# v's 1x1 convolution moved ahead of q's depthwise taps, and one more of v's taps computed off TensorE

## The chip, the cores and the metric

The kernel runs on the eight cores of one Trainium2 chip. Each core takes one image of 128 channels and 16x16 pixels and all the weights, and works alone; no data passes between cores. A core has a matrix engine (TensorE, PE in the rows), a vector engine (VectorE, DVE), an activation engine (ScalarE, ACT), a third elementwise engine (GpSimd, POOL) and a queue that starts transfers (SyncE, SP). Each engine takes its own instructions in the order in which they are written, and semaphores make one engine wait for another.

The metric is the device time of one execution, in microseconds (us): that of the slowest of the eight cores. A change counts as faster or slower here if it is over 1%, some 0.7 us, since that is about what a measurement of this kernel can tell from no change.

## The reference, cut to what matters

A group norm feeds a layer norm over channels, three 1x1 convolutions with a 3x3 depthwise convolution behind each, and a linear attention. After it come a local attention block and a mixture of eight experts, which the change does not touch.

```python
def dwconv3x3(x, w):      # each channel with its own 3x3 kernel: nine taps
    ...
fm = chan_layernorm(fmap, g)
q = dwconv3x3(conv1x1(fm, wq1), wq_dw)
k = dwconv3x3(conv1x1(fm, wk1), wk_dw)
v = dwconv3x3(conv1x1(fm, wv1), wv_dw)
q, k, v = map(split_heads, (q, k, v))        # 8 heads of 16 channels
q = jax.nn.softmax(q, axis=-1) * scale       # over a head's 16 channels
k = jax.nn.softmax(k, axis=-2)               # over the 256 pixels
ctx = jnp.einsum('bnd,bne->bde', k, v)
out = jnp.einsum('bnd,bde->bne', q, ctx)
out = jax.nn.silu(out)
return conv1x1(out, w_out)
```

## The kernel before

Everything is in float32, and a float32 matmul is issued as two passes, so that the trace counts two instructions for each. All tiles have 128 partitions. `bank[0]` to `bank[7]` are the accumulator banks, and `P[i]` is the first 256 columns of bank i.

The part of the program that the change touches runs from the 1x1 convolutions to the context matmul:

- **TensorE.** The 1x1 convolutions of q and k go to `P[5]` and `P[6]` (lines 460, 461). Then come q's depthwise taps, as matmuls with diagonal weights (`depthwise`, line 468): nine taps on two halves of the pixels, 18 matmuls, in three groups by the column of the tap (`SIDES`: center, left, right). Behind the first group stands v's 1x1 convolution into `P[7]` (line 477). Behind q's last tap come v's taps for the center and left columns, 12 matmuls into `P[2]`. Then TensorE turns `ek` (line 420), adds `v_part` into `P[2]` (line 487), turns `qn` (line 420), does one matmul on X (line 494) and the context matmul (line 498), which needs `ekT` and `vT`, two copies that ScalarE makes.
- **VectorE.** It writes q's scaled image (line 988) and k's (`kpad`, line 990), then computes k's nine taps by itself except for one (`key_tap`, lines 996 to 1005: the even taps add up in `P[1]`, the odd ones in `P[4]`). Between taps 4 and 5 it writes v's scaled image (`v_side[1]`, line 1012), which waits for v's 1x1 convolution. Then it adds k's two sums (line 1017), takes q's maximum over each head (line 1019, waits for q's last tap), k's maximum (1021), and subtracts q's (1023). Two of v's three right-column taps (`value_tap`, line 1027) and the rest of q's softmax (1032 to 1037) follow.
- **ScalarE.** It copies v's image into two side images, shifted by a pixel (lines 780, 781), makes the first of v's right-column taps in `P[7]` (line 791), rounds three blocks of expert weights (line 758), and waits for VectorE's subtraction. Then come the exponentials of q (794) and k (796), two more blocks of weights (758), and the copies `ekT` (799) and `vT` (801).

All of this order is written by hand; each engine's instructions are in the order in which they stand in the code. The names in the rows are the tiles', with the numbers left out.

Of the kernel before, what the change touches and what calls it, by code (L numbers as in the profile page):

```python
# [9 lines left out]
ALU = mybir.AluOpType  # L10
ACT = mybir.ActivationFunctionType
AX = mybir.AxisListType
# [27 lines left out]
TAPS = 9  # L40
# [51 lines left out]
def hybrid_kernel(nc, x_d, const_d, rows_d, taps_d, conv_d, attn_d, bv_d, gate_b_d, expert_d, comb_d, out_d):  # L92
    with ExitStack() as ctx:
        def sb(name, *shape, dtype=F32, stack=ctx):
            return stack.enter_context(nc.sbuf_tensor(name, list(shape), dtype))
# [4 lines left out]
        def sems(names):  # L100
            return [sem(n) for n in names.split()]
# [5 lines left out]
        P = [b[:, 0:PIX] for b in bank]  # L107
# [54 lines left out]
        xc, sq, rstd = (sb(n, C, PIX) for n in ("xc", "sq", "rstd"))  # L162
        qn, qc, vT, ek, ekT, silu = (
            sb(n, C, PIX) for n in ("qn", "qc", "vT", "ek", "ekT", "silu"))
        qmax, qsum, qrec = (sb(n, C, TILES * H) for n in ("qmax", "qsum", "qrec"))
        negkmax, ksum, krec = (sb(n, C, 1) for n in ("negkmax", "ksum", "krec"))
# [30 lines left out]
        with ExitStack() as convs:  # L197
# [3 lines left out]
            k_acc, k, v_part = (sb(n, C, PIX, stack=convs) for n in ("k_acc", "k", "v_part"))  # L201
            first_w = sb("first_w", C, 3 * C, stack=convs)
# [26 lines left out]
        q_first, k_first, v_first, q_side_ready, kpad_ready, v_side_ready, kt_even, kt_odd, k_ready = sems(  # L229
            "q_first k_first v_first q_side_ready kpad_ready v_side_ready kt_even kt_odd k_ready")  # L230
        qT_ready, qmax_ready, qd_ready, eq_ready = sems("qT_ready qmax_ready qd_ready eq_ready")
        q_norm, qn_ready, qc_ready, qc_copied, kmax_ready, ek_ready, ekT_ready, ekT_copied = sems(
            "q_norm qn_ready qc_ready qc_copied kmax_ready ek_ready ekT_ready ekT_copied")
# [34 lines left out]
        def made_before(pieces, e, f):  # L268

            return sum(len(pieces(i)) for i in range(e)) + sum(last <= f for _, last in pieces(e))  # L270
# [6 lines left out]
        def tile(t, k):  # L277
            return t[:, k * C:(k + 1) * C]
# [9 lines left out]
        def side_image(t, first=0, last=HW):  # L288

            return t[:, 1 + HW:1 + (PADW - 1) * HW].rearrange("p (y x) -> p y x", y=HW)[:, :, first:last]  # L290

        def neighbours(t, x, y, half):

            at = 1 + (y + half * HALF) * HW + x - 1
            return t[:, at:at + C]

        VALUE_TAPS = (2, 5, 8)

        def value_weight(i):
            return v_taps[:, VALUE_TAPS[i]:VALUE_TAPS[i] + 1]  # L300

        def value_image(i):

            y, x = divmod(VALUE_TAPS[i], 3)
            at = y * HW + x
            return v_side[x][:, at:at + PIX]
# [10 lines left out]
        def pixels(ap):  # L317
            return ap.rearrange("p (y x) -> p y x", y=HW)

        def heads(ap):  # L320
            return ap.rearrange("p (m d) -> p m d", d=D)

        def per_head(t):
            return t[:, :].unsqueeze(2).broadcast_to([C, TILES * H, D])
# [90 lines left out]
        def _(pe):  # L415
            mm, transpose = nc.tensor.matmul, nc.tensor.transpose

            def turn(dst, src, count, first=0):
                for k in range(count):
                    t = transpose(dst[:, k * C:(k + 1) * C], tile(src, first + k), ident)  # L420
                return t
# [37 lines left out]
            pe.wait_ge(xc_rest, 1)  # L459
            mm(P[5], tile(first_w, 0), xc[:, :], start=True, stop=True).then_inc(q_first, 1)  # L460
            mm(P[6], tile(first_w, 1), xc[:, :], start=True, stop=True).then_inc(k_first, 1)  # L461

            def depthwise(m, out, sides, n):

                x = SIDES[n]
                for half in range(2):
                    for y in range(3):
                        t = mm(tile(out, half), neighbours(sides[x], x, y, half), tile(diag[m], 3 * n + y),  # L468
                               start=(n == 0 and half == 0 and y == 0), stop=(m == 0 and n == 2 and y == 2), skip_group_check=True)
                return t  # L470

            for n in range(3):
                pe.wait_ge(diag_made, n + 1)
                pe.wait_ge(q_side_ready, n + 1)
                t = depthwise(0, P[0], q_side, n)
                if n == 0:
                    mm(P[7], tile(first_w, 2), xc[:, :], start=True, stop=True).then_inc(v_first, 1)
            t.then_inc(qT_ready, 1)
            for n in range(2):
                pe.wait_ge(diag_made, 3 + n + 1)  # L480
                pe.wait_ge(v_side_ready, n + 1)
                depthwise(1, P[2], v_side, n)
            pe.wait_ge(ek_ready, 1)
            turn(bank[4], ek, TILES).then_inc(ekT_ready, 1)
            pe.wait_ge(vt_part, len(VALUE_TAPS))
            for k in range(TILES):
                t = mm(tile(P[2], k), tile(v_part, k), ident, start=False, stop=True, skip_group_check=True)
# [9 lines left out]
            for k in range(TILES):  # L497
                t = mm(bank[6][:, 0:C], tile(ekT, k), tile(vT, k), start=(k == 0), stop=(k == TILES - 1))
# [63 lines left out]
            for k in range(TILES):  # L562
                t = mm(bank[7][:, k * C:(k + 1) * C], tile(hn, k), av_w, start=False, stop=True, skip_group_check=True)
# [7 lines left out]
            for k in range(TILES):  # L571
                t = mm(bank[7][:, 0:C], tile(avn, k), tile(pwT, k), start=(k == 0), stop=(k == TILES - 1))
# [61 lines left out]
            def hidden_pass(e, f, a, b):  # L634
                return mm(P[f], tile(w_split[e][0][a], f), hs_split[b][:, :], start=(a, b) == PASSES[0], stop=(a, b) == PASSES[-1])  # L635
# [67 lines left out]
            for f in range(FT):  # L703
                for a, b in PASSES[2 if f < FT - 1 else 0:]:
                    t = hidden_pass(0, f, a, b)
# [3 lines left out]
            for k in range(TILES):  # L709
                t = mm(bank[6][:, k * NE:(k + 1) * NE], tile(hs, k), gate_w, start=True, stop=True)  # L710
# [247 lines left out]
        def _(dve):  # L958
            V = nc.vector
# [33 lines left out]
            def key_tap(t):  # L993
                w, src = k_taps[:, t:t + 1], shifted(kpad, t)
                if t == 0:
                    V.tensor_scalar(pixels(P[1]), src, w, None, ALU.mult).then_inc(kt_even, 1)
                elif t == TAPS - 2:
                    dve.wait_ge(kt_odd, (t - 1) // 2)
                    V.scalar_tensor_tensor(pixels(k_acc[:, :]), src, w, pixels(P[4]), ALU.mult, ALU.add).then_inc(kt_odd, 1)
                elif t % 2:  # L1000
                    dve.wait_ge(kt_odd, (t - 1) // 2)
                    V.scalar_tensor_tensor(pixels(P[4]), src, w, pixels(P[4]), ALU.mult, ALU.add).then_inc(kt_odd, 1)
                else:
                    dve.wait_ge(kt_even, t // 2)
                    V.scalar_tensor_tensor(pixels(P[1]), src, w, pixels(P[1]), ALU.mult, ALU.add).then_inc(kt_even, 1)

            dve.wait_ge(kpad_ready, 1)
            dve.wait_ge(taps_in, 16)
            for t in (0, 2, 3, 4):
                key_tap(t)  # L1010
            dve.wait_ge(v_first, 1)
            V.tensor_tensor(side_image(v_side[1]), pixels(P[7]), pixels(rstd[:, :]), ALU.mult).then_inc(v_side_ready, 1)
            for t in range(5, TAPS):
                key_tap(t)
            dve.wait_ge(kt_odd, TAPS // 2)
            dve.wait_ge(kt_even, TAPS // 2 + 1)
            V.tensor_tensor(k[:, :], P[1], k_acc[:, :], ALU.add).then_inc(k_ready, 1)
            dve.wait_ge(qT_ready, 1)
            V.tensor_reduce(qmax[:, :], heads(P[0]), AX.X, ALU.max).then_inc(qmax_ready, 1)
            dve.wait_ge(k_ready, 1)  # L1020
            V.tensor_reduce(negkmax[:, :], k[:, :], AX.X, ALU.max, negate=True).then_inc(kmax_ready, 1)
            dve.wait_ge(qmax_ready, 1)
            V.tensor_tensor(heads(P[0]), heads(P[0]), per_head(qmax), ALU.subtract).then_inc(qd_ready, 1)
            def value_tap(i):

                dve.wait_ge(vt_part, i)
                V.scalar_tensor_tensor(v_part[:, :] if i == len(VALUE_TAPS) - 1 else P[7], value_image(i), value_weight(i), P[7],
                                       ALU.mult, ALU.add).then_inc(vt_part, 1)

            value_tap(1)  # L1030
            dve.wait_ge(eq_ready, 1)
            V.tensor_reduce(qsum[:, :], heads(P[0]), AX.X, ALU.add).then_inc(q_norm, 1)
            dve.wait_ge(q_norm, 1)
            V.reciprocal(qrec[:, :], qsum[:, :]).then_inc(q_norm, 1)
            value_tap(2)
            dve.wait_ge(q_norm, 2)
            V.tensor_tensor(heads(qn[:, :]), heads(P[0]), per_head(qrec), ALU.mult).then_inc(qn_ready, 1)
            dve.wait_ge(ek_ready, 1)
# [228 lines left out]
```

## Time and profile before

| | before |
|---|---|
| time, median of 3 runs | 71.55 us (71.32 to 72.09) |
| time of the profiled execution | 71.57 us |
| span of its slowest core (core 5) | 69.9 us |
| spans of the other cores | 67.4 to 69.3 us |
| TensorE busy | 62.9 us, 90% of the span |
| VectorE, ScalarE, GpSimd busy | 43.5, 44.8, 39.2 us |

A core's span goes from its first to its last instruction; the time of the execution holds 1.7 us more around the span of the slowest core. A row of the timeline gives the start, the duration, the engine, the line, the operation and the tiles (out <- in), and in brackets how long the engine sat idle before it and what ended that. Instructions overlap: the next of an engine can start before the last one's recorded end. The chain of waits follows the work that ended last, back from the end.

### The profile page before, as it was taken

The page shows a single profiled execution, that of the slowest core. Times are in us where ns is not written, and L with a number is a line of the kernel's source. Part 1 is how long each engine was busy: PE and PEld are TensorE (multiplying, and loading weights), DVE is VectorE, ACT ScalarE, POOL GpSimd, SP SyncE. Part 2 cuts the span into 40 slices and gives each one's busy share as a digit, 9 for nine tenths or more (in the row PEclk, how much of TensorE's full clock was granted, in tenths as well). Part 3 has the DMA queues.
Part 4 walks back from the last instruction along what each step waited for, and adds up shares of the span by engine and source line. Part 5 has one row for each costly group of instructions (what it writes and reads, how often), then busy time and mean ns, then how long its engine had stood idle before and what let it go on. Part 6 is the DMA issues. An engine that isn't in the chain of part 4 may idle for free.

```text
span 69.9 us, 1750 instructions; the slowest of 8 cores (67.4 to 69.9 us)
## 1 busy us (share of the span) xinstructions
PE 62.9 (90%) x630; PEld 56.2 (80%) x630; DVE 43.5 (62%) x123; ACT 44.8 (64%) x108; POOL 39.2 (56%) x60
## 2 busy tenths in 40 slices
PE   5979899999999799998997959999999999999910
PEld 5959595999998556776996739999999999999900
DVE  2034234968964274857658037897598589999850
ACT  2402359929699876444869587988795968767000
POOL 3904999999999945199940770037600045649100
PEclk9999999999999999999999999999999999999999
DMA  0797999999970000000000000000002960000002
GB/s 0 221 165 185 330 293 292 303 330 337 332 285 14 0 0 0 5 14 0 0 0 9 0 0 0 0 0 9 0 5 67 315 222 11 0 0 0 0 0 75
DMA packets 2780, 6.67 MB, mean 96 GB/s; under 512 B 450, under 2 KB 979, under 8 KB 2772
## 3 DMA queue, kind: packets, MB, share of 16 engines
q1 hardware_dynamic: 2480, 6.42, 29.6%
q10 hardware_dynamic: 292, 0.15, 0.7%
q8 instruction: 5, 0.08, 0.5%
q14 instruction: 3, 0.02, 0.1%
HBM read 6.43 MB, written 0.14 MB: 94 GB/s over the span
## 4 chain that ended last, share of the span: by engine, by line
PE 77%; DVE 6%; ACT 6%; DMA 5%; issue 2%; DVEq 0%; ACTq 0%
PE bank L635 17%; PE bank L666 15%; PE bank L468 11%; DMA X<-in_x 5%; PE bank L581 1%; PE bank L420 1%; PE bank L460 1%; PE bank L690 1%; PE bank L461 1%; PE bank L450 1%; PE bank L454 1%; PE bank L629 1%; PE bank L622 1%; PE bank L522 1%; PE bank L519 1%
## 5 line engine op out<-in xcount | busy, mean ns | idle before, releaser
L910 POOL TENSOR_TENSOR w_split_lo<-expert,w_split_hi 128x512 fp32r<-128x512 f32 x13 | 16.2, 1268 | 4.2 <-ACT w_split_hi L758 4.2
L870 ACT ACTIVATE hid<-bank,expert 128x256 f32<-128x256 f32 x32 | 13.5, 474 | 4.0 <-PE bank L635 3.2
L1163 DVE TENSOR_TENSOR hid_split_lo<-hid,hid_split_hi 128x512 fp32r<-128x512 f32 (+1 forms) x17 | 11.5, 693 | 0.2
L954 POOL TENSOR_TENSOR X<-X,prod_y 128x256 f32<-128x256 f32 x6 | 5.4, 904 | 9.0 <-DVE prod_y L1170 8.6
L635 PE MATMUL bank<-hs_split_hi,w_split_hi 128*128 128x256 f32 x32 | 9.2, 290 | 0.8 <-DVE hs_split_hi L1138 0.8
L635 PE MATMUL bank<-hs_split_hi,w_split_lo 128*128 128x256 f32 x32 | 9.0, 283 | 0.0
L635 PE MATMUL bank<-hs_split_lo,w_split_hi 128*128 128x256 f32 x32 | 8.8, 285 | 0.0
L666 PE MATMUL bank<-hid_split_lo,w_split_hi 128*128 128x256 f32 x28 | 8.1, 291 | 0.0
L666 PE MATMUL bank<-hid_split_hi,w_split_hi 128*128 128x256 f32 x28 | 8.1, 289 | 0.0
L666 PE MATMUL bank<-hid_split_hi,w_split_lo 128*128 128x256 f32 x28 | 7.9, 283 | 0.0
L758 ACT ACTIVATE w_split_hi<-expert 128x512 fp32r<-128x512 f32 x13 | 7.7, 619 | 0.0
L635 PEld LDWEIGHTS bank<-hs_split_hi,w_split_hi 128*128 128x128 f32 x32 | 6.0, 189 | 1.1 <-POOL w_split_lo L910 1.1
L635 PEld LDWEIGHTS bank<-hs_split_hi,w_split_lo 128*128 128x128 f32 x32 | 6.0, 189 | 0.0
L635 PEld LDWEIGHTS bank<-hs_split_lo,w_split_hi 128*128 128x128 f32 x32 | 5.9, 189 | 0.0
L872 ACT ACTIVATE hid_split_hi<-bank,expert 128x256 fp32r<-128x256 f32 x12 | 5.8, 484 | 0.0
L468 PEld LDWEIGHTS bank<-diag,q_side 128*128 128x128 f32 x36 | 5.2, 228 | 0.7 <-POOL diag L901 0.7
L666 PEld LDWEIGHTS bank<-hid_split_hi,w_split_hi 128*128 128x128 f32 x28 | 5.3, 188 | 0.2 <-issue 0.2
L666 PEld LDWEIGHTS bank<-hid_split_lo,w_split_hi 128*128 128x128 f32 x28 | 5.3, 188 | 0.2
L1154 DVE CAST hid_split_hi<-hid 128x512 fp32r<-128x512 f32 (+1 forms) x11 | 4.4, 398 | 1.6 <-ACT hid L870 1.6
L468 PE MATMUL bank<-diag,q_side 128*128 128x128 f32 x36 | 5.4, 313 | 0.0
L666 PEld LDWEIGHTS bank<-hid_split_hi,w_split_lo 128*128 128x128 f32 x28 | 5.3, 189 | 0.0
L434 PE MATMUL bank<-const-float32-0.0 128*128 128x256 f32 x17 | 4.3, 437 | 0.8 <-PEq L1260 0.8
(262 smaller groups left out, 145.3 us busy)
## 6 DMA issues: line engine op xcount, KB each, us to landing
expert<-in_expert SPq DMA_DIRECT2D x8, 514.5 KB, 11.9
share<-comb_rows SPq DMA_DIRECT2D x4, 256.0 KB, 3.6
con<-in_const SPq DMA_DIRECT2D x1, 342.0 KB, 9.6
attn_w<-in_attn SPq DMA_DIRECT2D x1, 324.0 KB, 8.7
conv_w<-in_conv SPq DMA_DIRECT2D x1, 199.0 KB, 3.3
taps_w<-in_taps ACTq DMA_DIRECT2D x1, 137.0 KB, 3.4
X<-in_x SPq DMA_DIRECT2D x1, 128.0 KB, 3.2
out<-X SPq DMA_DIRECT2D x1, 128.0 KB, 1.7
```

The costliest lines, as they stand in the source:

```text
L420: t = transpose(dst[:, k * C:(k + 1) * C], tile(src, first + k), ident)
L434: mm(P[i], zero.broadcast_to([C, C]), zero.broadcast_to([C, PIX]), start=True, stop=True)
L468: t = mm(tile(out, half), neighbours(sides[x], x, y, half), tile(diag[m], 3 * n + y), start=(n == 0 and half == 0 and y == 0), stop=(m == ...
L635: return mm(P[f], tile(w_split[e][0][a], f), hs_split[b][:, :], start=(a, b) == PASSES[0], stop=(a, b) == PASSES[-1])
L666: t = mm(P[FT + e % Y_BANKS], tile(w_split[e][1][a], f), hid_split[e % 2][b][:, f * PIX:(f + 1) * PIX], start=(f == 0 and (a, b) == PASSES ...
L758: S(w_split[e][layer][0][:, :], raw_weight(e, layer), ACT.Copy).then_inc(w_hi, 1)
L870: S(hid[e % 2][:, pixel], P[f], ACT.Gelu, bias=b1(e, f)).then_inc(gelu_done, 1)
L872: S(hid_split[e % 2][0][:, pixel], P[f], ACT.Gelu, bias=b1(e, f)).then_inc(gelu_hi, 1)
L910: G.tensor_tensor(w_split[e][layer][1][:, :], raw_weight(e, layer), w_split[e][layer][0][:, :].bitcast(F32), ALU.subtract).then_inc(w_read ...
L954: G.tensor_tensor(X2[:, :], X2[:, :], prod_y[e % Y_BANKS][:, :], ALU.add).then_inc(added, 1)
L1154: V.tensor_copy(hid_split[e % 2][0][:, part], hid[e % 2][:, part]).then_inc(hid_hi, 1)
L1163: V.tensor_tensor(low, hid[e % 2][:, part], high.bitcast(F32), ALU.subtract).then_inc(hid_lo, 1)
```

## The change

v's 1x1 convolution goes directly behind k's on TensorE. VectorE writes v's image two taps of k earlier. One more of v's taps, number 6 (left column, bottom row), is taken from TensorE (2 of v's 12 tap matmuls) and done on VectorE; of the now three taps on VectorE two stand in front of q's maximum and one behind the subtraction.

```diff
-        VALUE_TAPS = (2, 5, 8)
+        VALUE_TAPS = (2, 5, 8, 6)
...
             mm(P[6], tile(first_w, 1), xc[:, :], start=True, stop=True).then_inc(k_first, 1)
+            mm(P[7], tile(first_w, 2), xc[:, :], start=True, stop=True).then_inc(v_first, 1)
...
-                    for y in range(3):
+                    for y in range(3 if (m, n) != (1, 1) else 2):
...
-                if n == 0:
-                    mm(P[7], tile(first_w, 2), xc[:, :], start=True, stop=True).then_inc(v_first, 1)
...
-            for t in (0, 2, 3, 4):
+            for t in (0, 2):
                 key_tap(t)
             dve.wait_ge(v_first, 1)
             V.tensor_tensor(side_image(v_side[1]), pixels(P[7]), pixels(rstd[:, :]), ALU.mult).then_inc(v_side_ready, 1)
-            for t in range(5, TAPS):
+            for t in range(3, TAPS):
                 key_tap(t)
...
+            value_tap(1)
+            value_tap(2)
             dve.wait_ge(qT_ready, 1)
             V.tensor_reduce(qmax[:, :], heads(P[0]), AX.X, ALU.max).then_inc(qmax_ready, 1)
...
-            value_tap(1)
+            value_tap(3)
             dve.wait_ge(eq_ready, 1)
...
-            value_tap(2)
             dve.wait_ge(q_norm, 2)
```

On TensorE, from q's 1x1 convolution (`first_w` are the three 1x1 weights, `diag` the diagonal tap weights) to the context matmul, the order before was:

```order
L460 MATMUL bank<-xc,first_w 128x256
L461 MATMUL bank<-xc,first_w 128x256
L468 MATMUL bank<-diag,q_side 128x128 x6
L477 MATMUL bank<-xc,first_w 128x256
L468 MATMUL bank<-diag,q_side 128x128 x12
L468 MATMUL bank<-diag,v_side 128x128 x12
L420 MATMUL bank<-ident,ek 128x128 x2
L487 MATMUL bank<-ident,v_part 128x128 x2
```

and it is now:

```order
L460 MATMUL bank<-xc,first_w 128x256
L461 MATMUL bank<-xc,first_w 128x256
L462 MATMUL bank<-xc,first_w 128x256
L469 MATMUL bank<-diag,q_side 128x128 x18
L469 MATMUL bank<-diag,v_side 128x128 x10
L420 MATMUL bank<-ident,ek 128x128 x2
L486 MATMUL bank<-ident,v_part 128x128 x2
```

The third 1x1 convolution has moved in front of all of q's taps, and v's taps have gone from 12 matmuls to 10.

On VectorE, from k's last taps to the sum of q's softmax, the order before was:

```order
L1005 SCALAR_TENSOR_TENSOR bank<-kpad,taps_w,bank 128x256
L1017 TENSOR_TENSOR k<-bank,k_acc 128x256
L1019 TENSOR_REDUCE qmax<-bank 128x16
L1021 TENSOR_REDUCE negkmax<-k 128x1
L1023 TENSOR_TENSOR bank<-bank,qmax 128x256
L1027 SCALAR_TENSOR_TENSOR bank<-v_side,conv_w,bank 128x256
L1032 TENSOR_REDUCE qsum<-bank 128x16
```

and it is now:

```order
L1004 SCALAR_TENSOR_TENSOR bank<-kpad,taps_w,bank 128x256
L1016 TENSOR_TENSOR k<-bank,k_acc 128x256
L1021 SCALAR_TENSOR_TENSOR bank<-v_side,conv_w,bank 128x256 x2
L1027 TENSOR_REDUCE qmax<-bank 128x16
L1029 TENSOR_REDUCE negkmax<-k 128x1
L1031 TENSOR_TENSOR bank<-bank,qmax 128x256
L1021 SCALAR_TENSOR_TENSOR v_part<-v_side,conv_w,bank 128x256
L1034 TENSOR_REDUCE qsum<-bank 128x16
```

Two of v's taps now stand between k's sum and q's maximum, and v's last tap stands where the first of VectorE's two stood. ScalarE's and GpSimd's orders are as before.

## Rows read from the trace of the kernel before

**Rows 1.** The page: the profiled execution and its slowest core.
```profile
span 69.9 us, 1750 instructions; the slowest of 8 cores (67.4 to 69.9 us)
```

**Rows 2.** Span and granted TensorE clock of three of the cores.
```profile
core 3: 68.6 us, clock 0.975
...
core 5: 69.9 us, clock 1.000
core 6: 69.3 us, clock 1.000
```

**Rows 3.** Chain of waits, core 5: start, duration, engine, tile, line.
```profile
10.92 0.85 PE bank L461 x2
...
14.27 0.43 PE bank L477 x2
14.71 5.36 PE bank L468 x48
```

**Rows 4.** Timeline of TensorE, core 5: start, duration, engine, line, operation, tiles.
```profile
10.72 1.06 PE L461 MATMUL bank<-xc,first_w 128*128 128x256 f32 x2
11.76 2.51 PE L468 MATMUL bank<-diag,q_side 128*128 128x128 f32 x12
14.11 0.60 PE L477 MATMUL bank<-xc,first_w 128*128 128x256 f32 x2
14.54 2.84 PE L468 MATMUL bank<-diag,q_side 128*128 128x128 f32 x24
17.22 2.84 PE L468 MATMUL bank<-diag,v_side 128*128 128x128 f32 x24
...
20.79 0.60 PE L494 MATMUL bank<-X,center 128*128 128x256 f32 x2
21.22 0.69 PE L498 MATMUL bank<-vT,ekT 128*128 128x128 f32 x4
```

**Rows 5.** Timeline of TensorE's weight loads, core 5: those of the context matmul.
```profile
21.20 0.52 PEld L498 LDWEIGHTS bank<-vT,ekT 128*128 128x128 f32 x4 [0.22 <-ACT vT L801]
```

**Rows 6.** Timeline of VectorE, core 5, from k's first tap to q's maximum.
```profile
12.27 0.49 DVE L996 TENSOR_SCALAR bank<-kpad,taps_w 128x256 f32<-128x256 f32 x1
12.80 0.49 DVE L1005 SCALAR_TENSOR_TENSOR bank<-kpad,taps_w,bank 128x256 f32<-128x256 f32 x1
13.20 0.48 DVE L1002 SCALAR_TENSOR_TENSOR bank<-kpad,taps_w,bank 128x256 f32<-128x256 f32 x1
...
14.74 0.43 DVE L1012 TENSOR_TENSOR v_side<-bank,rstd 128x256 f32<-128x256 f32 x1 [0.67 <-PE bank L477]
15.09 0.48 DVE L1002 SCALAR_TENSOR_TENSOR bank<-kpad,taps_w,bank 128x256 f32<-128x256 f32 x1
...
16.84 0.42 DVE L1017 TENSOR_TENSOR k<-bank,k_acc 128x256 f32<-128x256 f32 x1
17.42 0.42 DVE L1019 TENSOR_REDUCE qmax<-bank 128x16 f32<-128x256 f32 x1 [0.15 <-PE bank L468]
```

**Rows 7.** Timeline of ScalarE, core 5, from q's exponential to the copy of v.
```profile
18.55 0.37 ACT L794 ACTIVATE bank<-bank 128x256 f32<-128x256 f32 x1 [0.54 <-DVE bank L1023]
...
20.36 0.37 ACT L799 ACTIVATE ekT<-bank 128x256 f32<-128x256 f32 x1
20.77 0.38 ACT L801 ACTIVATE vT<-bank 128x256 f32<-128x256 f32 x1
```

**Rows 8.** Timeline of VectorE, core 3: first tap, k's sum, q's maximum.
```profile
11.29 0.49 DVE L996 TENSOR_SCALAR bank<-kpad,taps_w 128x256 f32<-128x256 f32 x1
...
15.08 0.42 DVE L1017 TENSOR_TENSOR k<-bank,k_acc 128x256 f32<-128x256 f32 x1
15.65 0.42 DVE L1019 TENSOR_REDUCE qmax<-bank 128x16 f32<-128x256 f32 x1
```

**Rows 9.** Timeline of VectorE, core 6: first tap and q's maximum.
```profile
11.67 0.49 DVE L996 TENSOR_SCALAR bank<-kpad,taps_w 128x256 f32<-128x256 f32 x1
...
16.57 0.42 DVE L1019 TENSOR_REDUCE qmax<-bank 128x16 f32<-128x256 f32 x1
```

More of the change, by code:

```diff
@@ L1017, in _, with value_tap @@
             V.tensor_tensor(k[:, :], P[1], k_acc[:, :], ALU.add).then_inc(k_ready, 1)
+            def value_tap(i):
+                dve.wait_ge(vt_part, i)
+                V.scalar_tensor_tensor(v_part[:, :] if i == len(VALUE_TAPS) - 1 else P[7], value_image(i), value_weight(i), P[7],
+                                       ALU.mult, ALU.add).then_inc(vt_part, 1)
+            value_tap(1)
+            value_tap(2)
             dve.wait_ge(qT_ready, 1)
@@ L1023, in _ @@
             V.tensor_tensor(heads(P[0]), heads(P[0]), per_head(qmax), ALU.subtract).then_inc(qd_ready, 1)
[L1024 to L1028, printed above, removed]
-            value_tap(1)
+            value_tap(3)
             dve.wait_ge(eq_ready, 1)
```

## The prediction

> **What bounds the kernel now.** I read the spans of the cores first, since the metric is the slowest one. In the profiled execution that is core 5, with 69.9 us of the 71.57 us [rows 1, 2]; the next is core 6, 0.6 us behind. The sum below is made for core 5 against 71.57 us, which is 0.02 us over the median of the three runs, so that the two can be taken as one.
>
> The chain of waits came next. Around the change it runs along TensorE: v's 1x1 convolution takes 0.43 us in it, and q's and v's taps behind that 5.36 us [rows 3]. Read alone, this says that whatever TensorE is spared here is won.
>
> The weight loads say otherwise. The context matmul's first load was free to start when the one before it was done, but sat idle for 0.22 us until ScalarE's copy `vT` arrived, and started at 21.20 [rows 5]. TensorE's matmul on X began its two passes at 20.79 and the context matmul followed at 21.22, without a gap [rows 4]. So two strings arrive within hundredths of a microsecond of each other: TensorE's, and ScalarE's, which copies `ekT` at 20.36 and `vT` at 20.77, with no idle mark on either [rows 7]. ScalarE's string is therefore followed further back. It last sat idle ahead of q's exponential, for 0.54 us, waiting for VectorE's subtraction [rows 7]. That subtraction stands behind q's maximum, and the maximum waited 0.15 us for q's last tap [rows 6]. So what sets the end of this stage is when q's maximum starts (17.42). From there to the context matmul it is 21.20 - 17.42 = 3.78 us, along VectorE and ScalarE.
>
> One more thing is to be seen in the early part. The two passes of k's 1x1 convolution take 0.85 us in the chain, those of v's, of the same size, 0.43 [rows 3]. TensorE was at the lower of its two clock levels (1.2 GHz) at first and at the upper one (2.4 GHz) from somewhere in q's first taps on; the granted clock of core 5, 1.000 as a mean [rows 2], does not show this, the spacing does. Ahead of the rise TensorE had its matmuls nearly back to back.
>
> **The change, part by part.**
>
> *v's 1x1 convolution moved ahead.* k's began at 10.72 [rows 4], and with 0.85 us for a pair at the lower level TensorE was free at 11.57. q's taps began at 11.76, since q's image came late: 0.19 us of idle time. The moved convolution takes 11.57 to 12.42, again 0.85 us, and q's taps start at 12.42 instead of 11.76. At the upper level a tap pass takes (17.22 - 14.54) / 24 = 0.112 us [rows 4], at the lower twice that. The first 12 passes took 14.11 - 11.76 = 2.35 us; twelve at the upper level would take 1.34, so 1.01 / 0.112 = 9 passes ran at the lower level and the clock rose at about 11.76 + 9 x 0.223 = 13.77. If it rises then again, (13.77 - 12.42) / 0.223 = 6 of q's 36 passes run before the rise and 30 after it, and q's last tap is through at 13.77 + 30 x 0.112 = 17.12, against 17.22. The idle 0.19 us is filled at half speed and gives 0.10. The maximum could start 0.20 us behind that, as before (17.42 against 17.22): at 17.32.
>
> *Two tap matmuls fewer on TensorE.* Four passes of 0.112 us, 0.45 us. They stand behind q's taps, on TensorE's string, and v's taps then end at about 17.12 + 20 x 0.112 = 19.35. The rest of the string up to the context matmul follows some 0.5 us earlier than before, and waits there for `vT`. ScalarE takes `ekT` only when it has rounded its two blocks of weights, at 20.36, and there has been no wait ahead of that copy. So I cost the 0.45 us at nothing: what hides it is ScalarE's string, of 3.78 us from the maximum. With that cover gone it would be worth all of its 0.45 us.
>
> *VectorE ahead of the maximum.* This is where the change adds a wait: the maximum is queued behind two taps of v, and ScalarE's string stands behind the maximum. v's image now comes behind two of k's taps. Its input is there at about 12.42 + 0.2, and VectorE reaches it at 13.20, so that its idle time of 0.67 us goes [rows 6]. Without that wait, the nine taps and images from k's first tap to its sum are seen on core 3: 15.08 - 11.29 = 3.79 us [rows 8]. On core 5 the sum of k then starts at 12.27 + 3.79 = 16.06. The trace has no v tap behind a sum, but it has a tap behind an elementwise product of the same size, 0.35 us after that one's start (14.74 to 15.09). Then comes the second v tap, which needs the first: 0.53 us, as between k's first and second even tap (12.27 to 12.80). Then the maximum, which doesn't need the tap: 0.40 us (12.80 to 13.20) [rows 6]. So VectorE reaches the maximum at 16.06 + 0.35 + 0.53 + 0.40 = 17.34. Bounds: at least 0.40 for the dependent tap, which gives 17.21, less than TensorE's 17.32; at most 0.58 for the first v tap (16.84 to 17.42, which holds a wait), which gives 17.57. I take 17.34, from the nearest rows. Against 17.42 that is 0.08 us earlier, within -0.10 and +0.15.
>
> Here a page speaks against the change. The Trainium skill, "VectorE: DVE Perf Modes", section "The DRAIN you can't avoid", says that the next VectorE operation does not start before the pipe of the last has emptied. By that rule each of the twelve steps from k's first tap to the maximum would cost its whole recorded duration. The trace does not agree: taps that don't need each other start 0.40 us apart although each lasts 0.48 or 0.49 [rows 6].
>
> *VectorE behind the maximum.* The third v tap takes the place of the second and, like it, lies beside ScalarE's exponential; one tap between the reciprocal and q's product goes. Both feed TensorE's string alone, which waits anyway. Nothing is late there.
>
> *ScalarE.* Its side images of v and the next three weight blocks come earlier; the 0.54 us of idle time ahead of q's exponential grows. That is worth nothing, since the exponential waits for VectorE.
>
> **Sum.** 0.00 for the two matmuls, 0.08 less for the start of the maximum, everything behind the context matmul unchanged: 71.57 - 0.08 = 71.49, said as 71.5 us. On the other cores the same VectorE string is later than their maximum was: 11.67 + 5.07 = 16.74 against 16.57 on core 6, 0.17 us more [rows 9], and 16.36 against 15.65 on core 3, 0.71 us more [rows 8]. Their spans would be 69.5 and 69.3 us, still under core 5's 69.8.
>
> **The rivals.**
>
> *VectorE's queue ahead of the maximum becomes the bound on the slowest core (slower).* From k's first tap to the maximum it takes 5.07 us, whatever TensorE does. The change costs time on a core as soon as the maximum stood less than 5.07 us behind the first tap before: 5.15 on core 5, 4.90 on core 6, 4.36 on core 3. What shortens it is an earlier rise of TensorE's clock. If the slowest core of an execution is like core 6 the time is 71.57 + 0.17 = 71.74, if like core 3, 72.28. For it: two of the three cores read here are so. Against it: a late rise is one of the things that make a core the slowest, as on core 5. Chance 0.22, of which 0.06 for over 1%.
>
> *TensorE's string was the one that counted (faster).* Then its 0.45 and 0.10 us come through: 71.57 - 0.55 = 71.02. For it: the chain of waits, and matmuls without a gap up to 21.22. Against it: the load that ScalarE released at 21.20, and ScalarE's unbroken string behind the maximum. Chance 0.08; it is still within 1%.
>
> *VectorE runs each operation to its end (slower).* Two times 0.49, the image's 0.43, six taps of 0.48, the sum's 0.42 and two v taps of 0.48 make 5.67 us, the maximum at 17.94, 0.52 later: 72.09. The rows exclude it for k's taps; chance 0.02.
>
> *The clock's rise moves (either sign).* Another order ahead of the rise may shift it. Sooner helps little, as VectorE holds the maximum; if it comes one microsecond later, 4.5 passes more run at the lower level, 0.5 us: 72.0. Chance 0.06.
>
> **How the numbers follow.** The first case, that nothing to speak of changes, has 0.62. Faster by over 1% (under 70.84): 0.03, since no term reaches it. Slower by over 1%: 0.07, from the first rival's end and the clock. The rest, 0.90, is the same. The range takes the unknown spacing (-0.10, +0.15) and the spread of the runs shown (71.32 to 72.09): 71.1 to 72.1. It holds the first case, most of the first rival, and the third and fourth; the second falls just outside.
>
> **What would show it.** Right: q's maximum 5.0 to 5.2 us behind k's first tap on every core, with no wait on TensorE; the context matmul about 3.78 us behind the maximum, its load or its matmul with an idle time of some 0.3 us that ScalarE's `vT` ends; v's image without a wait; the cores' spans closer together. Wrong: the maximum waiting for TensorE's last q tap on most cores, or the context matmul less than 3.5 us behind the maximum (then ScalarE's string was not fixed), or a slowest core whose maximum came over 0.5 us later than its TensorE string allowed.

## The result, and the profile after

The changed kernel takes 72.02 us (median of 12 executions, 71.52 to 72.64), the kernel before 71.66 us beside it (12 executions). The ratio is 1.0077, with a 95% interval of 1.0044 to 1.011. That is slower by 0.36 us by the medians and by some 0.55 us by the ratio, where I had forecast 0.08 us less. (Ratios, here and below, compare executions in the chip's faster state alone, while medians take all.) The profiled execution took 71.99 us.

Its page, and the spans of four of its cores:

```profile
span 70.2 us, 1743 instructions; the slowest of 8 cores (68.1 to 70.2 us)
```

```profile
core 3: 68.7 us, clock 0.975
core 4: 69.6 us, clock 1.000
...
core 6: 69.6 us, clock 0.974
core 7: 70.2 us, clock 1.000
```

The slowest core is 0.3 us later than in [rows 1], and the fastest 0.7 us (67.4 to 68.1): the spans lie closer together, as forecast.

The timeline of VectorE on core 7, around the change (start, duration, engine, line, operation, tiles, idle time before):

```profile
11.73 0.49 DVE L995 TENSOR_SCALAR bank<-kpad,taps_w 128x256 f32<-128x256 f32 x1
12.25 0.49 DVE L1004 SCALAR_TENSOR_TENSOR bank<-kpad,taps_w,bank 128x256 f32<-128x256 f32 x1
12.65 0.42 DVE L1011 TENSOR_TENSOR v_side<-bank,rstd 128x256 f32<-128x256 f32 x1
...
15.52 0.42 DVE L1016 TENSOR_TENSOR k<-bank,k_acc 128x256 f32<-128x256 f32 x1
15.87 1.00 DVE L1021 SCALAR_TENSOR_TENSOR bank<-v_side,conv_w,bank 128x256 f32<-128x256 f32 x2
16.78 0.42 DVE L1027 TENSOR_REDUCE qmax<-bank 128x16 f32<-128x256 f32 x1
...
21.25 0.35 DVE L1046 SCALAR_TENSOR_TENSOR context<-bank,krec,con 128x128 f32<-128x128 f32 x1 [0.83 <-PE bank L497]
```

v's image no longer waits (0.67 us in [rows 6]). From k's first tap to q's maximum it is 16.78 - 11.73 = 5.05 us, and 5.05 or 5.06 us on each of the eight cores; before, it was 4.36 us on core 3 [rows 8], 4.90 on core 6 [rows 9] and 5.15 on core 5 [rows 6].

ScalarE and the weight loads of the context matmul, core 7:

```profile
19.71 0.37 ACT L798 ACTIVATE ekT<-bank 128x256 f32<-128x256 f32 x1
19.97 0.38 ACT L800 ACTIVATE vT<-bank 128x256 f32<-128x256 f32 x1
```

```profile
20.40 0.52 PEld L497 LDWEIGHTS bank<-vT,ekT 128*128 128x128 f32 x4 [0.41 <-ACT vT L800]
```

`vT` now starts 0.26 us behind `ekT`; in [rows 7] it was 0.41. From the maximum to the context matmul's load it is 20.40 - 16.78 = 3.62 us, not 3.78. So at the context product core 7 (21.25) is 0.80 us ahead of where the slowest core of before stood (22.05 on core 5). Of this lead 0.54 us was there at k's first tap already (11.73 against 12.27), and 0.26 us comes from the stage. The loss must lie behind it. It does: `combT` is the table of the experts' shares, which SyncE writes to memory and reads back spread over all partitions as `share` (four transfers), and `prod_y` is VectorE's first weighing of an expert by its share. First core 7 of the changed kernel, then core 5 of the kernel before, VectorE's timeline:

```profile
50.00 0.28 DVE L1215 COPY combT<-bank 16x128 f32<-16x128 f32 x1 [0.50 <-PE bank L724]
...
56.92 0.48 DVE L1171 SCALAR_TENSOR_TENSOR prod_y<-bank,expert,share 128x256 f32<-128x256 f32 x1 [1.72 <-DMA share<-comb_rows]
```

```profile
22.05 0.35 DVE L1045 SCALAR_TENSOR_TENSOR context<-bank,krec,con 128x128 f32<-128x128 f32 x1 [0.64 <-PE bank L498]
...
50.80 0.28 DVE L1214 COPY combT<-bank 16x128 f32<-16x128 f32 x1 [0.48 <-PE bank L725]
...
55.93 0.48 DVE L1170 SCALAR_TENSOR_TENSOR prod_y<-bank,expert,share 128x256 f32<-128x256 f32 x1
```

At `combT` the lead is still 0.80 us. At the weighing it has turned into a lag of 0.99, because VectorE waited 1.72 us for the shares; on core 5 of before it waited for nothing. From `combT` to the end core 7 takes 70.2 - 50.0 = 20.2 us; on cores without such a wait it is 19.0 to 19.1, in both kernels. So the wait of 1.72 us costs this core some 1.1 us; without it core 4, at 69.6 us with no such wait, would be about the slowest. The DMA issues (last number: median us from issue to landing) of the same two cores, after and before:

```profile
share<-comb_rows SPq DMA_DIRECT2D x4, 256.0 KB, 5.9
```

```profile
share<-comb_rows SPq DMA_DIRECT2D x4, 256.0 KB, 3.6
```

The kernel before has such waits too, of 0.25 to 1.06 us on five cores of its profile (the changed kernel: 0.20 to 1.72 us, on five as well), but there they stood on cores that had time to spare.

### The profile page after: what moved, and what is told of

Same layout as the page of the kernel before. It is cut to its first block, busy times and chain, and to the rows that moved or that the text cites. A ratio compares the mean times of both kernels' runs of the same rounds, so it can differ in the third digit from the quotient of the medians.

```text
span 70.2 us, 1743 instructions; the slowest of 8 cores (68.1 to 70.2 us)
## 1 busy us (share of the span) xinstructions
PE 63.2 (90%) x626; PEld 56.1 (80%) x626; DVE 44.1 (63%) x124; ACT 44.6 (64%) x108; POOL 39.0 (56%) x60
## 4 chain that ended last, share of the span: by engine, by line
PE 65%; DVE 19%; ACT 7%; issue 5%; DVEq 0%; ACTq 0%
PE bank L634 15%; PE bank L665 14%; PE bank L434 5%; DVE prod_y L1171 3%; DVE bank L1004 2%; PE bank L420 2%; DVE bank L1021 1%; PE bank L580 1%; PE bank L460 1%; PE bank L461 1%; PE bank L454 1%; PE bank L450 1%; DVE hid_split_lo L1164 1%; DVE X L1232 1%; DVE bank L1001 1%
## 5 line engine op out<-in xcount | busy, mean ns | idle before, releaser
L1171 DVE SCALAR_TENSOR_TENSOR prod_y<-bank,expert,share 128x256 f32<-128x256 f32 x8 | 3.8, 476 | 1.7 <-DMA share<-comb_rows 1.7
```

Of the source, the lines that this page charges most:

```text
L1171: V.scalar_tensor_tensor(prod_y[e % Y_BANKS][:, :], P[FT + e % Y_BANKS], b2(e), share[:, e * PIX:(e + 1) * PIX], ALU.add, ALU.mult).then_i ...
```

## The experiments

Three theories. **A:** VectorE's longer string ahead of the maximum holds back the slowest core by itself (my first rival). **B:** the change brings the faster cores to nearly the time of the slower ones, their share transfers come together and land late, and VectorE waits for them on a slow core. **C:** a fall of TensorE's clock that the traces show between 27 and 33 us on some cores meets slow cores more often.

**Shares taken early, in both kernels.** The four transfers are replaced by others of the same size, long before they are needed. These bring other numbers: the real shares are left out, and the time alone is of use.

```diff
+            sp.wait_ge(x1_ready, 2)
+            for k in range(NE // 2):
+                sp.dma_start(share[:, 2 * k * PIX:2 * (k + 1) * PIX], expert_d[k][:, 0:2 * PIX]).then_inc(share_in[k], 16)
             sp.wait_ge(combT_copied, 1)
...
-            for k in range(NE // 2):
-                sp.dma_start(share[...], comb_d[2 * k:2 * (k + 1)]...partition_broadcast(C)).then_inc(share_in[k], 16)
```

> The changed kernel, but the four share transfers (256 KB each, at about 52 us) are replaced by transfers of the same size from the first experts' weights at about 28 us, so VectorE never waits for them in the expert stage; the experts are then weighted with wrong numbers, and the rest is computed as before. Theory A (the loss is VectorE's longer queue ahead of q's maximum, on whichever core is slowest): the loss of about 0.8% stays, ratio to e2 about 1.005 to 1.010. Theory B (the stage itself is no slower on the late cores, but the cores now come closer together, their share transfers overlap, and VectorE waits for them on some core): ratio to e2 at most 1.000, some 0.998, since on late cores the stage from k's first tap to the context matmul is 0.2 us shorter.

> The kernel before, with the same replacement of the four share transfers (wrong weights of the experts, nothing else changed). In the profiled execution of the kernel before, the slowest core did not wait for its share. Theory A: 1.00 of the kernel before. Theory B: 0.995 to 1.00, since in some executions of the kernel before, too, the slowest core is one that waits for its share.

Measured: 0.9988 (0.9939 to 1.0038) for the changed kernel, 0.9990 (0.9947 to 1.0034) for the one before. With no wait for shares the two are alike, as B says; with six executions each the intervals are nearly as wide as the effect. In the profiled execution of the changed kernel (72.57 us) the slowest core, core 2, has no wait for shares but the fall of the clock that C names.

**One tap in front of the maximum instead of two**, and, as another kernel, **each weighing one step later**, so that the shares have more time.

```diff
             value_tap(1)
-            value_tap(2)
             dve.wait_ge(qT_ready, 1)
...
-            value_tap(3)
+            value_tap(2)
...
             V.reciprocal(qrec[:, :], qsum[:, :]).then_inc(q_norm, 1)
+            value_tap(3)
```

```diff
-            WEIGHED_AFTER = {(4, 0): (0,), (4, 1): (1,), (5, 0): (2,), (5, 1): (3,), (6, 0): (4,), (6, 1): (5,)}
+            WEIGHED_AFTER = {(4, 1): (0,), (5, 0): (1,), (5, 1): (2,), (6, 0): (3,), (6, 1): (4, 5)}
```

> The changed kernel with one of v's taps ahead of q's maximum instead of two (the second behind the subtraction, the third between the reciprocal and q's product). VectorE then reaches the maximum 4.54 us behind k's first tap instead of 5.07. Theory A: the loss goes; cores that TensorE doesn't hold gain 0.5 us against the changed kernel, ratio 0.995 to 1.000 of the kernel before. Theory B: the early cores are ahead of the late ones again by some 0.5 us, so fewer waits for the share: ratio also about 1.00, but with the stage on late cores (TensorE-bound) no faster than in the changed kernel.

> The changed kernel; VectorE weights the output of each expert one step later in its order (the first one behind the low parts of expert 4's second half instead of its first half, and so on), so that a share that lands late holds up less. Same result. Theory A: no change against the changed kernel, ratio 1.008 of the kernel before. Theory B: 0.3 to 0.6 us less than the changed kernel, ratio 0.999 to 1.004 of the kernel before.

Measured: 1.0003 (0.9942 to 1.0063) with one tap in front, too wide to tell; the maximum comes at 4.53 us on cores whose clock rises early and 4.73 to 5.04 on the others, and the context product 4.62 us behind it. 1.0013 (0.9968 to 1.0059) with the later weighing, whose profile has no wait for shares on any core. That points to B again, though the interval reaches nearly to the changed kernel's 1.0077.

**The clock's fall.** The granted clock in windows (columns: window, its length, TensorE's busy time and matmuls, clock, DMA share, GB/s) of core 0 in the kernel before with early shares:

```profile
28.00:29.00 1.00, 1.00 (x4) 0.50 0.79 166
29.00:30.00 1.00, 1.00 (x5) 0.50 0.77 266
30.00:31.00 1.00, 1.00 (x58) 0.50 0.08 31
```

VectorE's timeline on that core, then on core 1 of the same execution, which had no such fall, from the context product to the first operation of the experts:

```profile
19.91 0.35 DVE L1044 SCALAR_TENSOR_TENSOR context<-bank,krec,con 128x128 f32<-128x128 f32 x1 [0.64 <-PE bank L497]
...
40.36 0.42 DVE L1137 TENSOR_TENSOR hs_split_hi<-bank,rstd 128x256 fp32r<-128x256 f32 x1 [2.96 <-ACT rstd L750]
...
20.26 0.35 DVE L1044 SCALAR_TENSOR_TENSOR context<-bank,krec,con 128x128 f32<-128x128 f32 x1 [0.64 <-PE bank L497]
...
39.56 0.42 DVE L1137 TENSOR_TENSOR hs_split_hi<-bank,rstd 128x256 fp32r<-128x256 f32 x1 [2.96 <-ACT rstd L750]
```

With some 3 us of it at the lower level (1.2 GHz) the stage takes 20.45 us, all at the upper one (2.4 GHz) 19.30: the fall costs 1.15 us. TensorE is recorded busy ahead of the fall, but some of its matmuls there have one row (`minus_pad` and a row of ones, each against `bv`). TensorE's timeline, core 0:

```profile
24.38 0.71 PE L502 MATMUL bank<-bv,minus_pad 1*128 1x128 f32 x4
25.45 0.71 PE L533 MATMUL bank<-bv,ones 1*128 1x128 f32 x4
```

Two kernels hold these in 128 rows, 127 of them zero; a third puts four matmuls of zeros into TensorE's waits.

```diff
-        minus_pad = sb("minus_pad", 1, NG * C)
-        bv = sb("bv", 1, C)
+        minus_pad = sb("minus_pad", C, NG * C)
+        bv = sb("bv", C, C)
...
-                mm(bank[7][:, k * C:(k + 1) * C], ones[0:1, :], bv[:, :], ...)
+                mm(bank[7][:, k * C:(k + 1) * C], ones[:, :], bv[:, :], ...)
```

> The changed kernel with the two one-row operands of the attention block's bias matmuls (12 instructions between 26 and 28 us) held in 128 rows, 127 of them zero; same result, same number and size of instructions. Two VectorE memsets at the very start, before x has landed. Theory C: what makes executions of the changed kernel slow is a fall of TensorE's clock to its lower level at about 28 to 32 us on some cores, which costs that core 1.15 us (19.30 to 20.44 us from the context product to the expert stage); seen on 2 of 8 cores in each of the three profiles of the changed kernel's variants so far that had one. If it falls because one-row matmuls leave TensorE too little active, no core of the profile shows it here, and the time is 0.3 to 0.6 us under the changed kernel's: ratio 0.997 to 1.003 of the kernel before. Theory B (waits for the share) and theory A (VectorE's queue): no change, ratio about 1.007.

> The kernel before with the same full rows. Theory C: in the kernel before the fall meets early cores, which are not the slowest, so the time hardly moves: ratio 0.995 to 1.000 of the kernel before, and no core with the fall at 28 to 32 us in the profile. Theories A and B: ratio 1.00.

> The changed kernel with four more matmuls on zeros (0.2 us each) in places where TensorE waits: two ahead of the silu's, one ahead of the keys' projection, one ahead of the masks. Theory C, if idle time brings the fall: no core with the fall, ratio 0.997 to 1.003. If the fillers don't fit into the waits, up to 0.4 us more on every core: ratio 1.007 to 1.013. Theories A and B: ratio 1.007 or a little more.

Measured: full rows give 0.9998 (0.9968 to 1.0029) for the changed kernel and 0.9935 (0.9902 to 0.9968) for the one before; the fillers give 1.0027 (0.9996 to 1.0057). No theory had expected a ratio as low as 0.9935. In the profiles of full rows no core falls at that place, and the stage is shorter even so; core 1 of the kernel before in full rows, 19.07 us:

```profile
22.23 0.35 DVE L1049 SCALAR_TENSOR_TENSOR context<-bank,krec,con 128x128 f32<-128x128 f32 x1 [0.64 <-PE bank L499]
...
41.30 0.42 DVE L1142 TENSOR_TENSOR hs_split_hi<-bank,rstd 128x256 fp32r<-128x256 f32 x1 [2.96 <-ACT rstd L753]
```

But both kernels gain: 0.9998 / 0.9935 = 1.0063 is left between them, against 1.0077. So C costs time in either kernel and doesn't explain all of their difference.

It may explain a part. In all three profiles of the changed kernel's variants so far (early shares, one tap in front, later weighing) the slowest core has the fall; it shows a mean granted clock of 0.972 to 0.974 and a span of 70.6 to 70.9 us. The changed kernel as it is has a slowest core like that (0.974 or 0.975, 70.3 to 70.6 us) in four of the ten executions behind its ratio; the other six take 71.67 us in mean. Of the 31 executions of the kernel before that were measured beside the full rows, four have one, and the others take 71.57 us. The fillers point the same way: they leave the shares as they are, and with no fall in the profile the changed kernel goes from 1.0077 to 1.0027, though the stage is 0.1 us longer (19.40). How much of the first 1.0077 is the fall's and how much the shares' is not settled by this.

The changed kernel in full rows still waits for its shares, here on core 3, its slowest (VectorE's timeline):

```profile
56.44 0.48 DVE L1175 SCALAR_TENSOR_TENSOR prod_y<-bank,expert,share 128x256 f32<-128x256 f32 x1 [1.12 <-DMA share<-comb_rows]
```

**The moved convolution alone**, with v's image two taps earlier, and nothing else of the change.

```diff
             mm(P[6], tile(first_w, 1), xc[:, :], start=True, stop=True).then_inc(k_first, 1)
+            mm(P[7], tile(first_w, 2), xc[:, :], start=True, stop=True).then_inc(v_first, 1)
...
-            for t in (0, 2, 3, 4):
+            for t in (0, 2):
```

> One part alone: the kernel before with v's 1x1 convolution behind k's and v's image two taps earlier; three of v's taps off TensorE, both of VectorE's behind the maximum, as before. The maximum then stands 4.2 to 5.05 us behind k's first tap, wherever TensorE's last q tap lets it, and never later than before; from the maximum to the context product 4.63 us as before. Theory A: ratio 0.994 to 0.999 of the kernel before. Theory C: the same on most executions, with falls on early cores only, as in the kernel before. If the moved convolution itself does the harm: 1.005 or more.

Measured: 0.9992 (0.9955 to 1.0029), the context product 4.63 us behind the maximum. This part neither costs nor gains by its ratio; what costs lies, by subtraction, in the taps. Its profile shows that a late share on the slowest core doesn't need the taps: core 6, the slowest at 70.2 us, waits as long for them as cores of the changed kernel.

```profile
56.87 0.48 DVE L1169 SCALAR_TENSOR_TENSOR prod_y<-bank,expert,share 128x256 f32<-128x256 f32 x1 [1.41 <-DMA share<-comb_rows]
```

**Both causes out of the way.** Full rows with early shares, and full rows with the later weighing, each in both kernels, in one series with the kernel before:

> The changed kernel with its one-row matmuls in full rows (so that the clock does not fall at 28 to 32 us, as in f1) and with the share transfers replaced by early ones of the same size, issued at about 28 us (the experts are then weighted with wrong numbers; the load and the work of every engine stay). Neither a clock fall nor a wait for the shares can then add to a core. What is left between this kernel and g2 is VectorE's longer string ahead of q's maximum alone. Theory A (that string makes the slowest core later): 0.3 us above g2, as f1 was above f2 (71.59 against 71.25), ratio to the kernel before about 0.995. Theory B (the cores come closer together and their share transfers collide): within 0.1 us of g2, ratio about 0.990.

> The kernel before with the same two edits as g1 (the experts are weighted with wrong numbers here too). f2 had 0.9935 with the real share transfers, and in the profile before the slowest core had no wait for them, so taking them away should give little: both theories expect 0.988 to 0.993. The difference g1 - g2 is what counts: 0.3 us by A, under 0.1 us by B.

> The kernel before with full rows, and each expert's weighing on VectorE moved one step later, so that it does not wait for the shares as often. A complete kernel. If waits for the shares still cost the kernel before something: below f2's 0.9935, about 0.990; if not, 0.9935 again, or somewhat more if the later weighing moves work to the end.

> The changed kernel with full rows and the later weighing. A complete kernel. Theory B: the collisions no longer hold VectorE, so it comes from f1's 0.9998 to within 0.1 us of g3. Theory A: it stays 0.3 us above g3, about 0.995 to 0.998.

| time relative to the kernel before | changed | before |
|---|---|---|
| as it is | 1.0077 (1.0044 to 1.011) | 1 |
| full rows | 0.9998 (0.9968 to 1.0029) | 0.9935 (0.9902 to 0.9968) |
| early shares | 0.9988 (0.9939 to 1.0038) | 0.9990 (0.9947 to 1.0034) |
| full rows, early shares | 0.9953 (0.9922 to 0.9983) | 0.9962 (0.9922 to 1.0001) |
| full rows, later weighing | 0.9971 (0.9941 to 1.0002) | 0.9964 (0.9927 to 1.0001) |

With the shares as they come, the changed kernel is 0.6 to 0.8% behind; with early shares or the later weighing the ratios of the two are within 0.1%, three times over, each with an interval of 0.3 to 0.5% to either side. In microseconds, full rows with early shares take 71.10 (changed) and 71.25 (before), with the later weighing 71.38 and 71.22. A asked for 0.3 us in both pairs: the first speaks against it, while the second, at 0.16 us, lies halfway. (The later weighing doesn't take every wait away: two cores of the kernel before still wait 0.31 and 0.42 us in its profile.) The kernel before did not do as expected: early shares were to give 0.988 to 0.993 and give 0.9962, and the later weighing gives 0.9964, both above the 0.9935 of full rows alone. If that 0.9935 was low by chance, the difference in full rows is about half as large (0.9998 against some 0.996). One row of the changed kernel with both edits, core 3 (its slowest): the first weighing comes without an idle mark, 5.11 us behind `combT` (50.23), as on core 5 of before (55.93 - 50.80 = 5.13), not 6.92 as on core 7 above.

```profile
55.34 0.48 DVE L1175 SCALAR_TENSOR_TENSOR prod_y<-bank,expert,share 128x256 f32<-128x256 f32 x1
```

**Which part makes the shares late?** Two taps in front of the maximum without the fourth tap (and the same with early shares); and the fourth tap kept, but no tap in front. All in full rows and with v's convolution moved. The first, against the kernel before, with the lines of the moved convolution left out:

```diff
+            value_tap(1)
+            value_tap(2)
             dve.wait_ge(qT_ready, 1)
...
-            value_tap(1)
             dve.wait_ge(eq_ready, 1)
...
-            value_tap(2)
             dve.wait_ge(q_norm, 2)
```

The second, against the changed kernel in full rows:

```diff
-            value_tap(1)
-            value_tap(2)
             dve.wait_ge(qT_ready, 1)
...
-            value_tap(3)
+            value_tap(1)
...
             V.reciprocal(qrec[:, :], qsum[:, :]).then_inc(q_norm, 1)
+            value_tap(2)
...
             V.tensor_tensor(heads(qn[:, :]), heads(P[0]), per_head(qrec), ALU.mult).then_inc(qn_ready, 1)
+            value_tap(3)
```

> The kernel before in full rows, with v's 1x1 convolution and image moved ahead as in the change and both of VectorE's two v taps in front of q's maximum, but without the fourth tap: TensorE keeps its 12 matmuls for v. If the two taps in front are what costs (they hold the maximum at about 5.05 us behind k's first tap on every core, so that early cores come later and the share transfers are late more often): like the changed kernel in full rows (f1, 0.9998), at any rate 0.2 to 0.4 us above f2 (0.9935). If the fourth tap is what costs: like f2, 0.9935.

> h1 with the share transfers replaced by early ones of the same size (the experts are weighted with wrong numbers). If late shares are the way by which the two taps in front cost, this falls to g1 and g2 (0.9953 and 0.9962) or within 0.1 us of them, 0.2 us or more below h1; if the taps cost by themselves on the slowest core, it stays within 0.1 us of h1.

> The changed kernel in full rows with its fourth tap kept off TensorE, but with none of v's taps in front of q's maximum: one behind the subtraction, one behind the reciprocal, one behind q's product. The maximum then comes as TensorE allows, 4.2 to 5.2 us behind k's first tap. If the taps in front are what costs: f2's 0.9935, and up to 0.16 us less (0.991) if the shorter TensorE string is worth something here too; v's sum may come late instead, by about 0.4 us between the maximum and the context product, since VectorE makes its last tap only behind q's product, and then about 0.998. If the fourth tap costs: f1's 0.9998.

Measured: 0.9992 (0.9946 to 1.0038) for two taps in front, 0.9962 (0.9918 to 1.0007) with early shares as well, and 1.0092 (1.0051 to 1.0132) with none in front. The first two order as B has it, but at 71.38 and 71.33 us with these intervals they don't settle it: two taps in front may carry all of the loss or a part. By the medians the second is only 0.05 us below the first, where its expectation asked for 0.2 if late shares are the way. The third does not answer the question: v's sum comes late, as its expectation feared. VectorE makes v's last tap behind q's product, TensorE's add waits 0.84 us for it, and ScalarE's copy waits for the add. ScalarE's timeline, core 5:

```profile
19.45 0.37 ACT L800 ACTIVATE ekT<-bank 128x256 f32<-128x256 f32 x1
20.59 0.39 ACT L802 ACTIVATE vT<-bank 128x256 f32<-128x256 f32 x1 [0.77 <-PE bank L487]
```

The context product comes 5.35 us behind the maximum there, 0.88 later than in the changed kernel. So the place behind q's product is not a cheap one for v's last tap.

## Why the prediction was wrong

**VectorE ahead of the maximum: right.** The first v tap started 0.35 us behind k's sum and the maximum 5.05 us behind the first tap, for a forecast of 5.07. k's taps start 0.39 to 0.40 us apart at 0.48 us each here too, so the rule that the prediction took for a rival, each operation running to its end, does not hold for taps that don't need each other. The same section of the Trainium skill ("VectorE: DVE Perf Modes", "The DRAIN you can't avoid") adds: "A next op that is not held starts earlier", which the prediction left out; the trace's 0.39 to 0.40 us agree with that.

**"What hides it is ScalarE's string, of 3.78 us from the maximum": wrong, by 0.16 us.** I took ScalarE's string to be unbroken because no idle time was marked ahead of `vT`. TensorE's timeline of before, core 5, has the reason why it started 0.41 us behind `ekT`:

```profile
20.12 0.61 PE L487 MATMUL bank<-ident,v_part 128*128 128x128 f32 x4
```

The add that `vT` copies ended at 20.73, and `vT` began at 20.77: it had waited for TensorE. Two such copies can start 0.26 us apart though each lasts 0.37, so this wait of 0.15 us left only 0.04 us between their records, and no mark. In the changed kernel the add is through earlier and ScalarE's string alone counts: the context product comes 4.47 us behind the maximum instead of 4.63. The kernel with two taps in front and all 12 matmuls has 4.47 as well: with the maximum held back by VectorE, TensorE is ahead even without losing two. So the two matmuls themselves were worth nothing, as I had said, but the string was not fixed. By this, core 5's sum would have been 5.15 + 4.63 = 9.78 us from the first tap to the context product before, and 9.52 after: a gain of 0.26 us, more than the 0.08 that I summed. That 72.02 us lies inside my range of 71.1 to 72.1 all the same was luck: its upper end came from the spread of the runs, and not from a term that the change was to cost.

**"Everything behind the context matmul unchanged", and of the other cores "their spans would be 69.5 and 69.3 us, still under core 5's 69.8": this step failed.** That the others come later I had worked out: the same stage went from 4.36 + 4.63 = 8.99 us on core 3 to 9.52. But I carried the cores on to the end each by itself, at a fixed distance. Behind the context matmul lies a wait that is not fixed, the one for the shares. It was there in the trace of before, on five cores, and I had not looked behind the stage that I was pricing. On the slowest core of the changed kernel it took 1.72 us. The fall of the clock, 1.15 us on a core that has it, lies behind the context matmul too.

In full rows, where no profile has the fall, the runs show what the shares cost: with the shares as they come the changed kernel is 0.34 us behind the kernel before (71.59 against 71.25), and with early shares 0.15 us ahead of it (71.10 against 71.25), each pair in a series of its own. So there the changed kernel pays for late shares. In the first pair, how the loss divides between late shares and the fall stays open.

Why late shares cost the changed kernel more is argued. One half of B has support: in full rows with early shares the slowest core stands 0.68 us above the mean of its eight in the changed kernel and 0.85 in the one before (spans, means over the executions), with the later weighing 0.77 and 1.03. The other half, that the transfers land later because they come together, has little. In the profiles of full rows four of eight cores wait in either kernel, and the transfers take 4.3 us in the changed one and 4.1 in the other (mean of the cores' medians). It may be enough that more cores stand near the slowest, so that a wait which was always there falls on one that counts. The traces count each core's time from its own start, so no row shows two cores' transfers side by side, and no kernel was tried that spreads the cores again. The two taps in front are the likely part, by the times at the maximum, but not shown to be the whole.

**The rivals.** VectorE's queue did set the maximum on every core, as the first rival has it, but its price was mostly not paid there: with early shares its longer string costs nothing that these runs can tell. TensorE's string counted for 0.16 us of its 0.55, by its distance to `vT`. The clock rival named the wrong place: the clock matters by a fall some 15 us behind the rise in q's taps, and in both kernels.

## What to carry to other kernels

Price a change for the fast cores too: where all cores read or write memory at one point, a wait for a transfer need not be a constant, and when the faster cores come later, more of them stand where such a wait counts. Follow every such wait behind the changed stage to the end, with how much time it has to spare on each core. And where two strings meet, compare start-to-start distances with the shortest that the trace has, as an engine that waits 0.15 us may leave no idle mark.

## What the runs showed of the hardware

- TensorE's clock fell to its lower level for about 3 us between 27 and 33 us on some cores, while TensorE was recorded busy, and the stage took 1.15 us more. In the seven profiles with one-row matmuls and no fillers, 9 of 56 cores have the fall; in the nine with these matmuls in full rows, none of 72, and the stage takes 19.07 us in place of 19.30. The kernel before with this edit alone takes 71.25 us, 0.9935 (0.9902 to 0.9968): a version ahead of both kernels. Four matmuls of zeros in the waits kept the clock up on all eight cores of their profile too, but left the stage at 19.40.
- The same four transfers of 256 KB took between 3.6 and 5.9 us (medians of a core) from issue to landing in the two profiles.
